# Streaming constant products on TensorE in the gaps of a two-layer decoder

## The edit

A helper `stream(n, at)` issues n products of 384 columns, of the constants `ones` and `ident`, into a PSUM bank that nothing reads at the time. It is called at 22 places in TensorE's program, two of them in the loop over the four recurrent layers. In front of three of the places a wait on a semaphore is new (`vcols_ready`, `f0_copied`, `qt_copied1`). In the second cross attention `ahead` ends on 10 instead of 9: one head's product moves ahead of `flip_max(0)`.

```diff
--- before.py
+++ after.py
@@ -630,6 +630,11 @@
                 k = src.shape[0]
                 return pe.transpose(dst, src, idn[0:k, 0:k])
 
+            def stream(n, at):
+
+                for _ in range(n):
+                    mm(bank(at, 384), ones[:, :], ident[:, :].unsqueeze(1).to_broadcast([128, 3, 128]), start=True, stop=True)
+
 
             pe.wait_ge(on("x_loaded"), 16)
             for t in range(TT):
@@ -771,6 +776,8 @@
                 a_turn(0, r, 4 + r)
             for r in range(3):
                 a_kproj(0, r, 4 + r)
+            pe.wait_ge(on("attn0_dve"), ATTN0_DVE["vcols_ready"] + 1)
+            stream(6, 0)
             pe.wait_ge(on("attn0_dve"), ATTN0_DVE["kv_normal"] + 1)
             pe.wait_ge(on("k_copied"), 3)
 
@@ -778,6 +785,7 @@
                 r = slice(64 * (b % 2), 64 * (b % 2) + Q)
                 last = mm(bank(4 + b % 2, 128, 128 * (b // 2)), KV[r, b // 2, 0:128], KV[r, b // 2, 128:256], start=True, stop=True)
             last.then_inc(on("attn0_pe"), 1)
+            stream(2, 0)
             pe.wait_ge(on("attn0_dve"), ATTN0_DVE["kvm_ready"] + 1)
             pe.wait_ge(on("attn0_act"), ATTN0_ACT["q0_ready"] + 1)
             for b in range(B):
@@ -951,7 +959,7 @@
 
             def attend1(src):
                 pe.wait_ge(on("k_ones"), 3)
-                ahead = [0, 2, 3, 5, 6, 8, 9]
+                ahead = [0, 2, 3, 5, 6, 8, 10]
                 for r in range(NR):
                     first_rows(r)
                     for h in range(ahead[r - 1] if r else 0, ahead[r]):
@@ -965,6 +973,9 @@
                     for kt in range(KT):
                         early, late = row_steps(b)
                         scores(b, kt)
+                        if b == 0 and kt < 2:
+                            pe.wait_ge(on("qt_copied1"), 1 + H)
+                            stream(2 - kt, 6)
                         if kt in early and b + 1 < B:
                             row_step(b + 1, early[kt][1])
                         if kt == FLIP and b + 1 < B:
@@ -983,6 +994,7 @@
                     values(B - 1, kt)
                 last_batch(1)
 
+            stream(1, 0)
             pe.wait_ge(on("ln_in"), 2)
             mm(bank(0, N), center[:, :], X[:, :], start=True, stop=True).then_inc(on("ln_centred"), 1)
             pe.wait_ge(on("attn0_dve"), ATTN0_DVE["vm_ready"] + 1)
@@ -995,23 +1007,31 @@
             mm(bank(3, 3), ones[:, :], f1_s[:, 0, :], start=True, stop=True).then_inc(on("f1_mean"), 1)
             pe.wait_ge(on("y_ready"), 1)
             mm(bank(2, N), q0_w[:, :], Y[:, :], start=True, stop=True).then_inc(on("xq_made"), 1)
+            stream(6, 0)
             pe.wait_ge(on("vo_copied"), 1)
             for r in range(3):
                 a_turn(1, r, 4 + r)
             for r in range(3):
                 a_kproj(1, r, 4 + r)
+            stream(1, 0)
             pe.wait_ge(on("k_copied"), 6)
             f0_weights()
             pe.wait_ge(on("q_high"), 1)
             pe.wait_ge(on("f1_mean_read"), 1)
             for g in range(4):
+                if g == 2:
+                    pe.wait_ge(on("f0_copied"), 2)
+                if g >= 2:
+                    stream(1, 7)
                 a_rows(0, g, 3 * (g % 2))
             f1_weights()
             a_rows(0, 4)
             pe.wait_ge(on("f1_copied"), 3)
             a_shift(0, 0, 7)
             for g in range(5, G - 1):
+                stream(2, 6)
                 a_rows(0, g)
+            stream(1, 6)
             attend0()
 
 
@@ -1040,6 +1060,7 @@
 
             gained = lambda dst, w: mm(dst, w, DG[:, :], start=True, stop=True)
 
+            stream(4, 0)
             norm(2, X[:, :])
             pe.wait_ge(on("x1_loaded"), 64)
             x1_turn(q1_w, 6, "x1_turned", 128, flip)
@@ -1049,11 +1070,13 @@
             pe.wait_ge(on("f0_copied"), 3)
             pe.wait_ge(on("x1_copied"), 1)
             pe.wait_ge(on("x1_copied"), 2)
+            stream(3, 6)
             pe.wait_ge(on("ffn0_dve"), FFN0_DVE["fx_ready"] + 1)
             for n in range(2):
                 for t in range(3):
                     last = mm(bank((5, 6, 7, 3, 4, 0)[3 * n + t], N), f0T[:, n, 128 * t:128 * t + 128], Y[:, :], start=True, stop=True)
                 last.then_inc(on("ffn0_pe"), 1)
+            stream(5, 1)
             peak(1)
             x1_turn(v1_w, 5, "x1_turned", CA, gained)
             peak(2)
@@ -1062,6 +1085,7 @@
                 at = ((3, 4), (0, 7))[h // 8][h % 2]
                 last = mm(bank(at, CA, 128 * (h // 2 % 4)), q1T[rows, h // 2, :], k1T[rows, h // 2, :], start=True, stop=True)
             last.then_inc(on("kg1_made"), 1)
+            stream(7, 1)
             peak(3)
             pe.wait_ge(on("x1_copied"), 3)
             pe.wait_ge(on("kg1_copied"), 1)
@@ -1069,7 +1093,9 @@
                 rows = slice(64 * (h % 2), 64 * (h % 2) + 64)
                 last = mm(bank(4 + 2 * (h % 2) + h // 8, 128, 128 * (h // 2 % 4))[0:CA, :], v1T[rows, h // 2, :], o1_w[rows, h // 2, :], start=True, stop=True)
             last.then_inc(on("vo_made"), 1)
+            stream(4, 1)
             peak(4)
+            stream(3, 1)
             pe.wait_ge(on("ffn0_dve"), FFN0_DVE["fo_ready"] + 1)
             for t in range(3):
                 last = mm(bank(3, N), f0T[:, 2, 128 * t:128 * t + 128], PM[:, t, :], start=(t == 0), stop=(t == 2))
@@ -1116,11 +1142,14 @@
                     sums(1, 2 * i)
                 gates(0, i, tiles[2:6])
                 gates(1, i, tiles)
+                stream(7, 6)
                 gru(0, i)
+                stream(1, 7)
                 sums(0, 2 * i + 1)
                 gru(1, i)
                 sums(0, 2 * i + 2)
                 sums(1, 2 * i + 1)
+            stream(3, 2)
             sums(1, 2 * L)
             for s in range(2):
                 pe.wait_ge(on("hn_ready%d" % s), L + 1)
@@ -1132,9 +1161,11 @@
             turn(0, 0, 4)
             turn(0, 1, 6)
             norm(4, X[:, :])
+            stream(3, 2)
             pe.wait_ge(on("yx_ready"), 1)
             pe.wait_ge(on("vo_copied"), 2)
             heads_first(T1[:, :])
+            stream(2, 3)
             attend1(T1[:, :])
 
             pe.wait_ge(on("u_normal"), 2 * B)
@@ -1147,6 +1178,7 @@
 
             pe.wait_ge(on("f1_copied"), 3)
 
+            stream(9, 7)
             pe.wait_ge(on("tail_dve"), TAIL_DVE["xq_quant"] + 1)
             for t in range(TT):
                 last = flip(bank(1, 56, 56 * t).bitcast(BF16), xq1[:, t, :], identb)
@@ -1163,6 +1195,7 @@
             gate_up(1)
             for t in range(TT):
 
+                stream(2 if t else 7, 7)
                 pe.wait_ge(on("tq_quant"), t + 1)
                 for j in range(4):
                     last = flip(bank(7, 56, 64 * j).bitcast(BF16), tq1[:, 128 * j:128 * j + 128], identb)
```

## The program it belongs to

```python
x = x + L0_attn(_layernorm(x))          # 16 heads of 8: q @ (layernorm(k).T @ layernorm(v) / Q * temp + bias), then p2(gelu(p1(.)))
x = x + L0_xattn(_layernorm(x), ctx)    # 16 heads of 8 over 1,500 keys: softmax(clip(q @ k.T * scale)) @ v, then Wo
x = x + L0_ffn(_layernorm(x))           # block-quantized weights, activations quantized by their peak, gate * sigmoid(gate) * up
x = x + L1_attn(_layernorm(x))          # 4 layers of rmsnorm, gates, scan over the sequence, projection; 256 wide
x = x + L1_xattn(_layernorm(x), ctx)    # 16 heads of 64 over the normalized context, softmax, Wo
x = x + L1_ffn(_layernorm(x))           # ternary weights, 8-bit activations, silu(gate) * up
```

## Where the time went without the edit

| | |
|---|---|
| median of 3 runs | 953.09 us (952.83 to 953.21) |
| the profiled execution | 955.49 us, span 953.8 us |
| TensorE (PE) busy | 801.0 us, 84% of the span |
| VectorE (DVE) busy | 611.3 us, 64% |
| ScalarE (ACT) busy | 543.8 us, 57% |
| GpSimd (POOL) busy | 246.2 us, 26% |
| the chain that ended last | PE 66%, DVE 19%, ACT 8%, DMA 4%, issue 2% |

### Profiler output for the unedited kernel

One profiled execution on the slowest core, in us unless ns is written; L12 is line 12 of the kernel. 1 busy time (PEld: TensorE's weight loads), 2 busy tenths in 40 slices (PEclk: granted clock), 3 DMA queues, 4 the chain that ended last, 5 costly groups with the idle time before them and its releaser, 6 DMA issues.

```text
span 953.8 us, 10206 instructions
## 1 busy us (share of the span) xinstructions
PE 801.0 (84%) x3568; PEld 577.2 (61%) x3568; DVE 611.3 (64%) x846; ACT 543.8 (57%) x1010; POOL 246.2 (26%) x150
## 2 busy tenths in 40 slices
PE   5567999999999997557586568899999999999952
PEld 3345556556655565327574545588888888888731
DVE  2846889889999852745445466477677676661037
ACT  1343666666665631226745652779889789777402
POOL 4250000000000020000000010267676677678500
PEclk9676999999999996679987777799999999999975
DMA  5526435455533015010000000001011010000000
GB/s 135 119 54 140 95 93 129 114 114 115 135 84 88 21 53 199 0 49 1 0 1 0 0 15 12 3 25 37 10 45 27 19 45 18 4 20 22 1 0 10
DMA packets 48201, 48.95 MB, mean 51 GB/s; under 512 B 32110, under 2 KB 41782, under 8 KB 48149
## 3 DMA queue, kind: packets, MB, share of 16 engines
q1 hardware_dynamic: 42885, 45.71, 19.4%
q10 hardware_dynamic: 5265, 2.60, 1.1%
HBM read 28.67 MB, written 0.50 MB: 31 GB/s over the span
## 4 chain that ended last, share of the span: by engine, by line
PE 66%; DVE 19%; ACT 8%; DMA 4%; issue 2%; POOL 1%; ACTq 0%; POOLq 0%; SPq 0%; DVEq 0%
PE ps L892 12%; PE ps L739 11%; PE ps L829 5%; PE ps L876 4%; PE ps L877 4%; PE ps L878 4%; PE ps L631 4%; PE ps L703 4%; DMA scratch<-SH 3%; PE ps L725 3%; PE ps L914 3%; PE ps L1107 3%; DVE MX L1693 2%; DVE prob_room L1735 1%; DVE MXC L1666 1%
## 5 line engine op out<-in xcount | busy, mean ns | idle before, releaser
L621 POOL TENSOR_TENSOR PL<-P,PH 125x896 fp32r<-125x896 f32 x96 | 208.6, 2174 | 121.1 <-ACT PH L1371 121.1
L739 PE MATMUL ps<-prob_room,CX 125*97 125x448 f32 (+1 forms) x384 | 177.0, 543 | 0.0
L1245 ACT ACTIVATE prob_room<-ps,col_top 125x448 f32<-125x448 f32 x192 | 119.9, 633 | 47.8 <-PE ps L725 47.5
L1735 DVE SCALAR_TENSOR_TENSOR prob_room<-prob_room 125x448 f32<-125x448 f32 x192 | 112.3, 618 | 23.6 <-ACT prob_room L1245 16.1
L1666 DVE TENSOR_REDUCE MXC<-ps 128x2 f32<-128x1000 f32 (+1 forms) x77 | 88.3, 1147 | 56.8 <-PE ps L829 56.8
L1368 ACT ACTIVATE P<-ps,col_top 125x896 f32<-125x896 f32 x96 | 97.0, 1010 | 45.4 <-PE ps L878 44.7
L1693 DVE TENSOR_REDUCE MX<-ps 112x1 f32<-112x1500 f32 x64 | 109.3, 1712 | 15.4 <-PE ps L703 14.8
L725 PE MATMUL ps<-QS,KS 98*125 98x224 f32 x384 | 117.3, 388 | 0.7 <-DMA QS<-scratch 0.6
L725 PEld LDWEIGHTS ps<-QS,KS 98*125 98x125 f32 x384 | 71.4, 191 | 57.8 <-issue 47.1
L1371 ACT ACTIVATE PH<-ps,col_top 125x896 fp32r<-125x896 f32 x96 | 96.1, 1001 | 0.0
L703 PE MATMUL ps<-KS,QS 96*112 96x500 f32 x192 | 71.3, 482 | 6.0 <-DVE MX L1693 6.0
(11 more groups left out here) (366 smaller groups left out, 1477.1 us busy)
## 6 DMA issues: line engine op xcount, KB each, us to landing
KS<-KH SPq DMA_DIRECT2D x64, 187.5 KB, 3.8
RB<-scratch SPq DMA_DIRECT2D x14, 448.0 KB, 3.7
KS<-KL SPq DMA_DIRECT2D x32, 187.5 KB, 3.9
raw<-in_ctx_dram SPq DMA_DIRECT2D x8, 562.5 KB
CX<-in_ctx_dram SPq DMA_DIRECT2D x7, 562.5 KB
prob_room<-scratch SPq DMA_DIRECT2D x16, 224.0 KB, 3.1
wide_room<-in_L_attn_Whg_dram SPq DMA_DIRECT2D x4, 768.0 KB, 7.6
prob_room<-in_L_attn_Wo_dram SPq DMA_DIRECT2D x4, 384.0 KB, 8.1
```

The costliest lines, as they stand in the source:

```text
L621: pool.tensor_tensor(PL[g % 3][:, :, :], P1[g % 2][:, :, :], PH[g % 3][:, :, :].bitcast(F32), ALU.subtract).then_inc(on("p_split"), 1)
L739: mm(bank(6 + half, n)[0:CA, :], CX0[b % 4][:, kt, :], P[:, i % PB, 0:n], start=(kt == 0), stop=(kt == KT - 1)).then_inc(on("p_used"), 1)
L1245: fn(P[:, i % PB, 0:HALF], bank(3 + i % SB, HALF)[0:KP, :], ACT.Exp, bias=col_top[0:KP, 0:1]).then_inc(on("p_made"), 1)
L1735: stt(P[:, i % PB, 0:HALF], P[:, i % PB, 0:HALF], TOP_EXP, LB[half][0:KP, :], ALU.min, ALU.max).then_inc(on("p_clipped"), 1)
```

## Measured

The edit saved 2.6% of the run time.

The kernel with the streams takes 928.5 us (median of 4 runs, 925.86 to 930.54) against 953.02 us before, a ratio of 0.9743 (95% interval 0.9721 to 0.9765): 24.5 us faster. The profiled execution is the fastest of the four, 925.86 us with a span of 924.1 us, and that of the kernel before, at 955.49 us, is slower than its median; so differences read from the two traces add up to 29.7 us.

The account below looks back on a forecast made before the run. The prediction took TensorE's lowered clock between two long full-clock stretches to cost at most 59 us. About half, 30 us, would count, less 5 us for overruns: 953 - 30 + 5 = 928 us, range 915 to 942.

Parts of the forecast that it names:

- one factor: Between the two long stretches: about half of the 59 us of possible gain was expected to count, 30 us.
- The price of the two levels: Same twelve instructions at either clock: 2.54 us after 0.82 us of idle, 4.63 us after 7.79 us of idle.
- the stretches' 59 us: Five stretches at clocks of 0.53 to 0.84: busy time saved if all ran at 1.00, 59 us in all.
- the two long stretches: 97 to 362 and 626 to 905 us: TensorE busy nearly throughout at clock 1.00, nothing added, left alone.
- Streams longer than their gap: Streams overrunning their gaps delay the work behind them, as TensorE works in order: 5 us taken off the gain.
- The named term: First recurrent layer: seven products, 5.1 us, in a gap of 0.82 us, a delay of some 4 us.
- those that the prediction called small: Overruns elsewhere than the first recurrent layer; together with that layer's some 4 us, 5 us taken off.
- The other side: Streams do not raise the clock, run at 1.3 us each and overrun most gaps: 20 us added, 973 us; slower 0.08.
- five stretches: Stretches outside the two long ones, at clocks 0.64, 0.70, 0.84, 0.78 and 0.53; 15.8, 13.0, 13.7, 11.3 and 5.6 us possible.

## Review

### Why the prediction was right, and where its one factor was not

The prediction of 928 us, in a range of 915 to 942 us, met 928.5 us, and the main cause is the one that it named: the streamed products hold TensorE's granted clock up while it waits, and the real products behind the gaps then run in nearly half the time (two groups in the first block in 1.16 and 1.99 us, against 2.08 and 3.67). With the new waits and the moved product but no streamed products the kernel took 953.23 us, a ratio of 0.9997 to before. With products in the same number and places, but 8 columns wide instead of 384, it took 954.75 us, and the clock from 27 to 97 us stayed at 0.63 (0.64 before); with the wide ones it is 0.97 in the same work. The Trainium skill, "TensorE: Matmul & The Clock Gate", section "What's actually happening", says that "the default state is throttled, and activity releases the throttle". The trace agrees for the wide products, with the mean clock of the first stages going from 0.64 to 0.97; with the thin ones it stayed at 0.63.

**The price of the two levels.** The prediction took a projection of twelve instructions, 4.63 us behind a long gap and 2.54 us behind a short one, as the effect of the clock. That held: behind the same gap in the second recurrent layer, with seven streamed products in it and 3.27 us of idle left, the projection took 2.54 us. A gap filled in part is no sure thing: in the fourth layer, with 4.54 us left, it took 4.09 us, and in the kernel with three more streamed products ahead of the recurrent block it took 3.69 us in the second layer too, with 3.30 us left. The estimate of 0.73 us for a streamed product at the full clock was close: seven took 4.68 us, 0.67 each.

**About half of the stretches' 59 us would count.** The prediction took 59 us as the most that a full clock between the two long stretches could give back, counted 30 us of it and took 5 off again for overruns. The medians differ by 24.5 us; with the two overruns measured below, 3.6 and 2.1 us, that is 30.2 us of gain (35.4 us by the two traces, which differ by 29.7). So the half held in the sum, and in hardly a stretch alone: one factor for stretches with different limits was the weak term, and that it met the sum so closely is luck. Between the two traces the first stages gained 11.1 of 15.8 us and the first rows of the second cross attention, with the way into them, 9.5 of 11.3. The recurrent block gained 5.8 of 13.7 us, the first feed-forward part 2.9 of 13.0 (2.6 in the kernel without the first recurrent layer's products, which is the same up to there) and the last part 1.2 of 5.6.

The traces say why. In the kernel before, the chain of work that ended last ran on TensorE for 38 of 70 us in the first stages and 46 of 61 in the first rows of the second cross attention, but 44 of 132 in the recurrent block, 28 of 71 in the feed-forward part and 4 of 37 in the last part (sums of the chain's pieces in each stretch). Between the third and fourth peak of the feed-forward part TensorE's products are hidden behind VectorE: it was idle for 6.88 us behind them, and from one peak's transposition to the next it took 403.93 - 392.07 = 11.86 us before and 390.47 - 378.69 = 11.78 us after, with products of 3.73 us right behind the third in both. From the fourth to the fifth the products in between went from 3.36 to 1.99 us, and the time only from 411.69 - 403.93 = 7.76 to 397.92 - 390.47 = 7.45 us. TensorE's timeline at the fourth and fifth transposition, of the kernel before and then of the kernel after:

```profile
403.93 0.37 PE L631 MATMUL ps<-ident,st 128*1 128x128 f32 x1 [6.88 <-DVE st L1875]
...
411.69 0.37 PE L631 MATMUL ps<-ident,st 128*1 128x128 f32 x1 [3.14 <-DVE st L1875]
```

```profile
390.47 0.27 PE L631 MATMUL ps<-ident,st 128*1 128x128 f32 x1 [0.99 <-DVE st L1908]
...
397.92 0.27 PE L631 MATMUL ps<-ident,st 128*1 128x128 f32 x1 [1.74 <-DVE st L1908]
```

In the last part one tile followed the other 939.59 - 935.34 = 4.25 us later before and 910.38 - 906.13 = 4.25 us after; VectorE was busy for 13.90 of 16 us there before and 13.82 after. A clock twice as fast is worth little behind an engine that is not waiting for TensorE. And the first feed-forward part lost its clock again at its end: the products were 16.0 us ahead of the old trace at the recurrent block's input projection (410.64 against 426.65 us), but that projection then took 3.33 us instead of 1.74, and the lead at the first gates was 13.2 us. Three more streamed products in the 2.15 us ahead of it brought it back to 1.74 us; the kernel as a whole then took 926.83 us (0.9721, 0.9701 to 0.9741, against 0.9743, 0.9721 to 0.9765), which does not show it in the total.

**Streams longer than their gap cost some 5 us, 4 of them in the first recurrent layer.** Seven products stand there ahead of a wait that had been 0.82 us long. VectorE's scan ended at 431.83 us and the projection started at 435.42, 3.6 us late. Without these seven products, the others kept, the kernel took 922.8 us, 5.6 us less than with them (by the ratios, 3 us more or less), and the time from this layer's gates to the next layer's was 22.2 us against 25.65 us with them at equal gates: 3.4 us. The named term was right. Another overrun was among those that the prediction called small: the second peak's transposition, behind five streamed products, started at 372.82 us, where VectorE's maximum had been done at 369.14 + 1.55 = 370.69, so 2.1 us were lost. The later layers had room, as forecast: 3.27, 1.35 and 4.54 us of idle remained behind their seven products.

VectorE's timeline of the kernel with the streams, around that peak (the 2.44 us are its wait for the transposition):

```profile
369.14 1.55 DVE L1908 TENSOR_REDUCE st<-PM 128x1 f32<-128x1344 f32 x1
373.13 0.28 DVE L1910 TENSOR_REDUCE st<-ps 1x1 f32<-1x128 f32 x1 [2.44 <-PE ps L631]
```

**The two long stretches would not change.** They were already at a clock of 1.00. The second took 290.96 us before and 290.91 after (from a product for the row maxima at 626.08 and 597.62 us to the transpositions of X). The first took 0.8 us longer after (267.15 us from the second transposition of maxima to its last product, against 266.33), and 1.8 and 2.0 us longer in the two other kernels with wide streams; why stays open.

**The other side did not come about.** The case for a slower kernel was that the streams would not raise the clock. They did, in each of the five stretches (to 0.85 at least).

### What to carry to other kernels

Where TensorE waits for other engines in a chain that comes back to it, look at the granted clock of that stretch and at one product's length behind a long and a short gap; wide products of constants into a bank that nothing reads can buy the difference back, here 24.5 of 953 us. Size each stream by the gap in the trace, at the price of the full clock: where a loop's first pass has a shorter gap than the others it is better left out (worth 3.4 us here on the spot). Leave room for an execution in which the stream itself runs at the lower clock (next section). Count only the products that the chain runs through: behind a busy VectorE the faster clock brought 1.2 of 5.6 us.

### What the runs showed of the hardware that was not expected

More busy time in the profile did not bring more clock: products 8 columns wide raised TensorE's busy time between 27 and 97 us from 43.91 to 50.71 us, and the clock went from 0.64 to 0.63.

The clock falls in different gaps in different executions of the same instructions. The kernel with the streams and the one that leaves out the first layer's seven products are the same up to that layer, and yet four streamed products behind the first cross attention took 2.83 us in one (granted clock 1.00 from 353 to 357 us) and 4.52 us in the other (0.66 from 355 to 360 us), where they overran their gap: the centring product started with no idle before it, at 359.61 us, while VectorE had finished X at 357.94 + 0.62 = 358.56. TensorE's timeline of the kernel with the streams and then of the one without the first layer's seven, and VectorE's of the latter:

```profile
353.42 2.83 PE L636 MATMUL ps<-ident,ones 128*128 128x384 f32 x8
```

```profile
355.26 4.52 PE L636 MATMUL ps<-ident,ones 128*128 128x384 f32 x8
359.61 0.92 PE L659 MATMUL ps<-X,center 128*128 128x448 f32 x2
```

```profile
357.94 0.62 DVE L1903 TENSOR_TENSOR X<-X,T 128x448 f32<-128x448 f32 x1
```

So a stream that fits its gap at the full clock can be too long for it in another execution; here that cost 1.05 us. The runs of the kernel with the streams spread over 4.7 us (925.86 to 930.54), but that spread is not shown to come from this: 21 runs of the kernel before spread over 7.4 us (950.90 to 958.26). The Trainium skill, "TensorE: Matmul & The Clock Gate", section "What's actually happening", says that the number of products at the lower clock varies from run to run of one kernel. These two rows agree. Which gap loses the clock in which execution was not settled here.
